# Rotating the query of each head without exchanging its rope rows first

**Profiler page.** The page is one execution under the profiler, slowest core; times in us unless marked ns, Lnnn a source line. Parts: engine busy times, 40 slices in busy tenths (PEclk is TensorE's granted clock), DMA queues, the critical chain, the costliest instruction groups (busy, mean ns, idle before and its releaser), DMA issues.

```text
span 1515.0 us, 35638 instructions
## 1 busy us (share of the span) xinstructions
PE 1271.1 (84%) x12848; PEld 773.5 (51%) x12848; DVE 1088.8 (72%) x1826; ACT 980.5 (65%) x1901; POOL 776.5 (51%) x408
## 2 busy tenths in 40 slices
PE   6797887878888887999985788888888878789996
PEld 4444555555555555445553455554555555544553
DVE  6547788787888787245577778887888788724555
ACT  6448788788888887111126878888888888711111
POOL 2108899896767665000012767766676676500000
PEclk9659999999999999999998999999999999999999
DMA  7559788888887778600100887877888687860000
GB/s 272 156 191 166 150 178 160 166 179 157 155 157 150 153 137 148 190 1 15 69 22 22 149 150 149 160 142 145 157 154 157 130 160 150 148 191 2 15 14 28
DMA packets 631411, 196.62 MB, mean 130 GB/s; under 512 B 612800, under 2 KB 618048, under 8 KB 630464
## 3 DMA queue, kind: packets, MB, share of 16 engines
q1 hardware_dynamic: 631360, 195.94, 61.9%
HBM read 37.36 MB, written 7.50 MB: 30 GB/s over the span
## 4 chain that ended last, share of the span: by engine, by line
issue 32%; PE 24%; DVE 18%; POOL 14%; ACT 11%; DMA 1%; DVEq 0%; POOLq 0%; ACTq 0%; SPq 0%
DVE nmax L948 8%; PE ps L1271 7%; ACT ps L714 5%; ACT work L721 4%; DVE work L1004 4%; POOL work L504 3%; POOL work L506 3%; PE ps L1256 3%; PE ps L1260 3%; PE ps L1259 3%; POOL work L510 3%; POOL work L508 3%; PE ps L1222 1%; PE ps L1218 1%; DVE big L988 1%
## 5 line engine op out<-in xcount | busy, mean ns | idle before, releaser
L948 DVE TENSOR_REDUCE nmax<-ps 128x1 f32<-128x1024 f32 (+7 forms) x512 | 366.7, 748 | 122.0 <-PE ps L1260 121.4
L714 ACT ACTIVATE ps<-ps,nmax 128x1024 f32<-128x1024 f32 (+7 forms) x512 | 365.4, 715 | 84.4 <-DVE nmax L948 83.7
L1004 DVE SCALAR_TENSOR_TENSOR work<-ps,work 128x1024 f16<-128x1024 f32 (+1 forms) x320 | 357.1, 1116 | 55.7 <-ACT work L721 46.8
L721 ACT ACTIVATE work<-ps 128x1024 f16<-128x1024 f32 (+1 forms) x320 | 300.1, 938 | 37.3 <-ACT ps L714 3.0
L1256 PE MATMUL ps<-akT,work 128*128 128x512 f16 (+3 forms) x768 | 254.0, 331 | 68.1 <-DVE work L1004 51.8
L503 POOL TENSOR_TENSOR work<-work,sin_d 64x1024 f32<-64x1024 f32 x62 | 146.1, 2356 | 305.3 <-DVE work L968 218.3
L1259 PE MATMUL ps<-akT,work 128*128 128x512 f16 (+3 forms) x768 | 252.4, 329 | 0.0
L1260 PE MATMUL ps<-akT,work 128*128 128x512 f16 (+3 forms) x768 | 252.4, 329 | 0.0
L1300 PE MATMUL ps<-lat,work 128*128 128x64 f16 x2304 | 238.3, 194 | 9.6 <-DMA work<-work 4.4
L1302 PE MATMUL ps<-lat,work 128*128 128x64 f16 x2304 | 238.5, 194 | 0.0
L1301 PE MATMUL ps<-lat,work 128*128 128x64 f16 x2304 | 238.5, 194 | 0.0
(11 more groups left out here) (157 smaller groups left out, 2126.6 us busy)
## 6 DMA issues: line engine op xcount, KB each, us to landing
work<-work SPq DMA_TRANSPOSE x640, 3.2
big<-in_x SPq DMA_DIRECT2D x4, 1024.0 KB, 6.5
big<-in_wot SPq DMA_DIRECT2D x8, 512.0 KB, 4.6
work<-in_wot SPq DMA_DIRECT2D x8, 512.0 KB, 4.8
work<-in_x SPq DMA_DIRECT2D x8, 512.0 KB, 5.0
work<-split_weights SPq DMA_DIRECT2D x2, 2048.0 KB, 13.8
out<-work SPq DMA_DIRECT2D x8, 512.0 KB, 2.8
work<-split_weights SPq DMA_DIRECT2D x2, 1184.0 KB, 8.1
```

Of the source, the lines that this page charges most:

```text
L714: ins = act.activation(scores_of(e)[:, lo:hi], scores_of(e)[:, lo:hi], ACT.Exp, bias=nmax[:, k:k + 1], accum_out=rsum[:, a, i:i + 1])
L721: act.activation(parts[j][:, 0:cols], scores_of(e)[:, 0:cols], ACT.Copy, scale=PSCALE).then_inc(hi_ready, 1)
L948: ins = dve.tensor_reduce(nmax[:, k:k + 1], scores_of(e)[:, lo:hi], AX_X, ALU.max, negate=True)
L1004: dve.scalar_tensor_tensor(out=parts[j][:, cols:2 * cols], in0=scores_of(e)[:, 0:cols], scalar=PSCALE, in1=parts[j][:, 0:cols], op0=ALU.mu ...
```

**Old kernel.**

| what | value |
|---|---|
| median of 3 runs | 1520.8 us |
| profiled execution: time, span | 1516.89 us, 1515.0 us |
| TensorE matmuls busy | 1271.1 us (84%) |
| VectorE busy | 1088.8 us (72%) |
| ScalarE busy | 980.5 us (65%) |
| GpSimd busy | 776.5 us (51%) |
| ScalarE's exponentials, L714: idle before them | 84.4 us, 83.7 of it for VectorE's maxima, L948 |
| GpSimd on one head, start of L503 to end of L510 | 565.09 to 576.36 us |
| ScalarE's exchange, L688; VectorE's, L968 | 1.05 us; 0.69 us each |
| start of ScalarE's copy of a query, L682, of two successive heads | 561.40 us, 576.78 us |
| granted clock of TensorE | 0.947 of full |

**Computes.**

```python
def _apply_rope(x, cos, sin):
    x1 = x[..., 0::2]
    x2 = x[..., 1::2]
    r1 = x1 * cos - x2 * sin
    r2 = x1 * sin + x2 * cos
    return jnp.stack([r1, r2], axis=-1).reshape(x.shape)

q = _rms_norm(x @ wq_a.T, q_norm_w) @ wq_b.T
q_pe = _apply_rope(q_pe, cos[None, :, None, :], sin[None, :, None, :])
scores = (jnp.einsum('bshd,bthd->bhst', q_nope, k_nope) + jnp.einsum('bshd,btd->bhst', q_pe, k_pe)) * scale
probs = jax.nn.softmax(scores, axis=-1)          # causal
out = jnp.einsum('bhst,bthd->bshd', probs, v).reshape(b, s, NH * V_DIM)
return out @ wo.T
```

**Modification.** ScalarE's exchange goes. GpSimd multiplies the high half of the copied query by its sines and writes the product into the low half's rows of `qv`, as soon as the copy is there; VectorE's exchange becomes a product of the low half, read out of PSUM and scaled, with its sines, written into the high half's rows. The sines are those of the source rows, whose sign is opposite, so the last step subtracts. GpSimd keeps five operations, with one more wait on its own steps, and waits for VectorE's product only before the third. TensorE may write the query's bank again only after VectorE's product as well as ScalarE's copy. The first head of each batch is rotated by VectorE as before.

```diff
--- before.py
+++ after.py
@@ -498,15 +498,16 @@
 
             rows = slice(ROPE, P)
             pool.wait_ge(q_ready, n)
-            pool.wait_ge(q_swapped, n + 1)
+            pool.wait_ge(q_copied, n + 1)
+            pool.tensor_tensor(qv[a][LOW_HALF, :], qf[HIGH_HALF, :], sin_d[HIGH_HALF, :], ALU.mult).then_inc(q_step, 1)
+            pool.wait_ge(q_step, n * 4 + (1 - 4 * (b + 1)))
+            pool.tensor_tensor(qf[rows, :], qf[rows, :], cos_d[rows, :], ALU.mult).then_inc(q_step, 1)
             pool.wait_ge(q_swapped_dve, n - b)
-            pool.tensor_tensor(qv[a][rows, :], qv[a][rows, :], sin_d[rows, :], ALU.mult)
-            pool.tensor_tensor(qf[rows, :], qf[rows, :], cos_d[rows, :], ALU.mult).then_inc(q_step, 1)
-            pool.wait_ge(q_step, n * 3 + (1 - 3 * (b + 1)))
-            pool.tensor_tensor(qf[rows, :], qf[rows, :], qv[a][rows, :], ALU.add).then_inc(q_step, 1)
-            pool.wait_ge(q_step, n * 3 + (2 - 3 * (b + 1)))
+            pool.wait_ge(q_step, n * 4 + (2 - 4 * (b + 1)))
+            pool.tensor_tensor(qf[rows, :], qf[rows, :], qv[a][rows, :], ALU.subtract).then_inc(q_step, 1)
+            pool.wait_ge(q_step, n * 4 + (3 - 4 * (b + 1)))
             pool.tensor_tensor(qh[a][:, :], qf[:, :], one.broadcast_to([P, SEQ]), ALU.mult).then_inc(q_step, 1)
-            pool.wait_ge(q_step, n * 3 + (3 - 3 * (b + 1)))
+            pool.wait_ge(q_step, n * 4 + (4 - 4 * (b + 1)))
             pool.tensor_tensor(ql[a][:, :], qf[:, :], qh[a][:, :], ALU.subtract).then_inc(q_ready, 1)
 
         def split_latents(t, g):
@@ -682,11 +683,6 @@
             act.activation(qf.rearrange("p (h s) -> p h s", h=2), ps[:, bank:bank + 2, :], ACT.Copy,
                            scale=1.0 / WSCALE).then_inc(q_copied, 1)
 
-        def exchange(n, a):
-
-            act.wait_ge(q_copied, n + 1)
-            act.activation(qv[a][LOW_HALF, :], qf[HIGH_HALF, :], ACT.Copy).then_inc(q_swapped, 1)
-
         def first_query(b):
 
             act.wait_ge(q_ready, b * NH)
@@ -705,7 +701,6 @@
             if kind == "Q":
                 if not last:
                     query(head_no(b, p + 1, a), 2 * (e % SLOTS))
-                    exchange(head_no(b, p + 1, a), a)
                 return
             j, cols = ring_of(e), width_of(e)
             act.wait_ge(max_ready, s_no(b, p, e) + 1)
@@ -738,7 +733,6 @@
                 entry(b, p, first, e, last)
                 if first and e == 0:
                     query(b * NH + 1, FIRST_BANK[1])
-                    exchange(b * NH + 1, 1)
                 if e in SUMS_AT["act"] and not first:
                     turn_sums(b, p - 1, SUMS_AT["act"].index(e))
 
@@ -952,7 +946,7 @@
 
             rows = slice(ROPE, P)
             for n, (c, count, swapped, ready) in enumerate(((1, b + 1, half_swapped, half_ready),
-                                                            (0, b * NH + 1, q_swapped, q_ready))):
+                                                            (0, b + 1, q_swapped, q_ready))):
                 rotate_chain.start(b * 2 + n)
                 cols = slice(c * BANK, (c + 1) * BANK)
                 dve.wait_ge(swapped, count)
@@ -962,10 +956,13 @@
                 rotate_chain.step(dve.tensor_copy(qh[0][:, cols], qf[:, cols]))
                 dve.tensor_tensor(ql[0][:, cols], qf[:, cols], qh[0][:, cols], ALU.subtract).then_inc(ready, 1)
 
-        def exchange(n, a):
+        def cross_sine(n, a, bank):
 
             dve.wait_ge(q_copied, n + 1)
-            dve.tensor_copy(qv[a][HIGH_HALF, :], qf[LOW_HALF, :]).then_inc(q_swapped_dve, 1)
+            dve.scalar_tensor_tensor(
+                out=qv[a][HIGH_HALF, :].rearrange("p (h s) -> p h s", h=2), in0=ps[LOW_HALF, bank:bank + 2, :],
+                scalar=1.0 / WSCALE, in1=sin_d[LOW_HALF, :].rearrange("p (h s) -> p h s", h=2),
+                op0=ALU.mult, op1=ALU.mult).then_inc(q_swapped_dve, 1)
 
         def invert(b, p, a):
 
@@ -1008,11 +1005,11 @@
             for e in range(NE):
                 largest(b, p, e)
                 if e == 0 and not first:
-                    exchange(head_no(b, p, 1), 1)
+                    cross_sine(head_no(b, p, 1), 1, 2 * (Q_SLOT[1] % SLOTS))
                 if e == 1 and first:
-                    exchange(head_no(b, p, 1), 1)
+                    cross_sine(head_no(b, p, 1), 1, FIRST_BANK[1])
                 if e - 1 == Q_SLOT[0] and not last:
-                    exchange(head_no(b, p + 1, 0), 0)
+                    cross_sine(head_no(b, p + 1, 0), 0, 2 * (Q_SLOT[0] % SLOTS))
                 if e:
                     low_part(b, p, e - 1)
                 if e == INVERT_AT[1] and not first:
@@ -1235,6 +1232,7 @@
                     pe.wait_ge(lo_ready, s_no(b, of, before) + 1)
                 elif not (last and e >= SLOTS):
                     pe.wait_ge(q_copied, head_no(b, of + 1, ENTRIES[before][1]) + 1)
+                    pe.wait_ge(q_swapped_dve, head_no(b, of + 1, ENTRIES[before][1]) - b)
             elif e == 0:
                 pe.wait_ge(q_copied, b * NH + 1)
             elif b == 0:
@@ -1287,6 +1285,7 @@
             if first and e == 0:
                 pe.wait_ge(lat_made, (b + 1) * NGROUP)
                 pe.wait_ge(q_copied, b * NH + 2)
+                pe.wait_ge(q_swapped_dve, b * NH + 1 - b)
             if e == HEAD_START[a] and not (first and b == 0):
                 pe.wait_ge(o_ready, p * 2 + (a + b * NH - 1))
             if e == HEAD_START[1] and not first:
```

**Forecast.** The prediction took the seam between heads, with GpSimd's rotation loop almost without slack, as the bound. From 1520.8 us it took off 24 us for GpSimd and added 9 us for VectorE: about 1505 us, between 1486 and 1526 us.

**Effect.** Run time went up by 1.3%.

| | before | after |
|---|---|---|
| median of 20 runs each | 1514.57 us | 1534.59 us |
| lowest to highest | 1494.73 to 1528.21 us | 1514.49 to 1542.54 us |
| profiled execution: time, span | 1516.89 us, 1515.0 us | 1542.54 us, 1540.7 us |
| mean granted clock in it | 0.947 | 0.918 |

The ratio is 1.0133, with a 95% interval of 1.0094 to 1.0171. The profiled execution of the changed kernel was its slowest; a second profile of it, further down, shows the same pattern.

What follows compares the result with a forecast made beforehand.

Steps and rivals of the forecast that it cites:

- faster by over 1%: Whole kernel: chance 0.52, against 0.37 for within 1% and 0.11 for slower by over 1%.
- GpSimd's late rotation held up every second seam: Seam between heads: GpSimd starting about 2.6 us earlier removes the wait at every second seam, 24 us over 31 pairs.
- GpSimd was the releaser: Seam at 561 us: GpSimd's last subtraction, some 0.8 us late, released TensorE's first score product, though the row names VectorE.
- The price of 0.79 us a pair: Every second seam: loss removed by GpSimd's earlier start, the mean of nine waits, times 31 pairs, 24 us.
- ScalarE's exchange was worth nothing: ScalarE's 1.05 us exchange: dropping it gains nothing, since ScalarE waited there for VectorE's maximum anyway.
- VectorE's product costs about 0.3 us in a pair: VectorE's copy becomes a product 0.54 us longer; after idle time of 0.64 and 0.17 us, 9 us shows in all.
- The strongest way to the other side: GpSimd's lateness is absorbed elsewhere and VectorE's 0.54 us is paid 62 times, 33 us, giving about 1554 us.
- TensorE would not wait for the bank that this product holds: Query's bank: held until VectorE's product ends, about when TensorE comes back to it, so nothing was counted.

Runs made afterwards that it cites:

- the eight traces compared: Second-batch traces: kernel before; changed kernel; it with six, eleven, twenty memsets, an extra GpSimd product, VectorE's copy, that copy with GpSimd waiting; full-clock pairs 29.96 to 30.62 us.

**Why the prediction was wrong.**

The prediction was 1505 us, range 1486 to 1526 us, with faster by over 1% as the likeliest outcome. The kernel took 1534.59 us against 1514.57 us, 1.0133 times as long.

**The main cause is TensorE's clock.** In every head TensorE waits 1.7 to 2.0 us for VectorE's low part before it projects a query. In some heads the granted clock falls to half (1.2 GHz) at just that query, the ten products take 4.0 us instead of 2.3 us, and ScalarE and VectorE wait behind them, which costs the head up to 1.7 us. Before the change this happened in 16 of 58 heads, after it in 36 and, in a second profile, in 35. With seven products that nobody reads put ahead of each query, so that TensorE was not idle there, the clock stayed at 1.00. The kernel before then took 1494.69 us and the changed one 1477.23 us. The 58 heads fell from 909.1 to 887.1 us before and from 931.9 to 874.1 us after. So the clock costs 22.0 us before and 57.8 us after, 35.8 us more, against which the change gains 13.0 us: together the 22.8 us by which the heads got longer. Taken from the 1514.57 us of 20 runs, a gain of 13.0 and a loss of 35.8 us give 1537.4 us, against the 1534.59 us measured.

**That GpSimd's late rotation held up every second seam** (24 us, less 9 us for VectorE) **was right, in mechanism and nearly in size.** ScalarE and TensorE waited for the end of GpSimd's rotation 26 and 18 times before the change and once each after it, and the full-clock pair, two heads with their queries at full clock, went from 30.52 to 30.17 us. With the clock held in both kernels the gain is 13.0 us in 58 heads, where the prediction had 24 - 9 = 15 us for all. That GpSimd was the releaser, although the row of TensorE's first score product named VectorE, fits this. The price of 0.79 us a pair was read from ScalarE's waits for GpSimd and not from TensorE's at the seam (0.31 us in the row at 561.45 us), so that it came near is in part luck: early against late start of GpSimd, with a copy on VectorE in both, measured 29.96 against 30.62 us, 0.66 us a pair or 20 us for 31 pairs.

**That ScalarE's exchange was worth nothing fits.** With that exchange gone, a copy on VectorE and GpSimd waiting for it as before, the kernel took 1510.53 us, ratio 1.0003 (0.9936 to 1.0069), and its full-clock pair was 30.62 us, no shorter than the 30.53 us before the change.

**That VectorE's product costs about 0.3 us in a pair was right at full clock, and not the whole of its cost.** The product took 1.22 us against 0.69 us; with a copy put back in its place the full-clock pair shortened by 0.21 us, and that is rather a lower bound, as GpSimd's work beside it stretched the copy to 0.79 us in the median and 2.87 us at most. But the kernel with the copy also had 26 of 58 queries at half clock instead of 36, and its heads were 15.0 us shorter in sum (916.9 against 931.9 us). The Trainium skill, "VectorE: DVE Perf Modes", section "Why PSUM operands drop a tier", says that an fp32 operation with an operand in PSUM runs at the basic rate; the trace agrees, with 1.22 us for a product out of PSUM against 0.69 us for a copy of the same 1024 elements in SBUF, but no run here separates the place of the operand from the kind of operation. The strongest way to the other side that the prediction named, VectorE's 0.54 us paid 62 times (33 us), was not what happened: with the clock held the changed kernel is the faster one. That TensorE would not wait for the bank that this product holds was right, too: no wait in the trace names it.

**The step that failed is the one that is not in the sum:** it took a seam's gain at full clock and added it up over all heads, as though the clock of the query were a given. What the runs showed in its place is 35.8 us more lost to the clock. The rows for it were in the trace of before:

```profile
541.75 0.39 PE L1271 MATMUL ps<-akT,wq0h 128*128 128x512 f16 x1 [1.97 <-DVE work L1004]
...
573.96 0.39 PE L1271 MATMUL ps<-akT,wq0h 128*128 128x512 f16 x1 [1.97 <-DVE work L1004]
```

The query at 541.75 us ran at a granted clock of 0.58 after an idle time of 1.97 us, and the one at 573.96 us at 1.00 after the same 1.97 us. In the 7.9 us ahead of each, idle time included, TensorE was busy for the same 5.47 us. So neither the idle time nor the work just ahead of it decides alone. That the moment at which the wait comes decides fits this, and a change of every head's length moves all these moments; no run tested it by itself. The Trainium skill, "TensorE: Matmul & The Clock Gate", section "What's actually happening", says that the clock follows how busy the array was of late, and that what watches it runs on by itself and is not restarted with the kernel; the trace agrees, as 1.00 and 0.58 after equal idle times are what such a watch would give, but it does not show it.

**Why the falls doubled is open in part.** It is not the length of the full-clock pair alone: with 20 memsets on VectorE that pair was 30.5 us, as before the change, and 33 of 58 queries still ran at half clock (1543.83 us). The memsets lengthened the half-clock pair as well (33.88 against 33.50 us), and up to 7 queries in a row ran at half clock instead of 3. The kernel before has a full-clock pair of 30.53 us and a half-clock pair of only 33.43 us, since GpSimd's lateness delays a fast query's head and hides in part behind a slow query: a slow query costs 1.22 us there at the seam where GpSimd is late, and 1.68 us after the change. That both lengths count fits the eight traces compared (it was read from them afterwards), but was not tested. An attempt to restore the lateness alone, by one more operation on GpSimd, gave 12 of 27 queries at half clock in the second batch against 15 after and 8 before the change, and overloaded GpSimd in the first batch (1554.37 us).

The starting point hid some of the miss: the prediction counted from 1520.8 us, the median of 3 runs, and the median of 20 was 1514.57 us. From there the same sum gives 1499.6 us.

**What to carry to other kernels.**

Where TensorE idles once in every turn of a loop and then has a burst of products on the path, look at the granted clock of that burst in many turns before anything is added up: if like idle times end sometimes at full and sometimes at half clock, the average turn holds a share of each, and a change to the turn can shift that share by more than it gains. Products that nobody reads, put into the idle time, took the question away here and were worth 22 us in the kernel before and 57 us in the changed one. Compare two such kernels also with the clock held in both; otherwise a step that is right looks wrong.

**What the runs showed of the hardware.**

- After an idle time of TensorE of 1.68 or 1.97 us, a little after a shorter one of 0.5 to 0.7 us, the granted clock fell from 2.4 to 1.2 GHz at the query in some turns and stayed in others (16 falls in 58 turns before the change, 36 after it). The seven products that nobody reads, put ahead of each query, left gaps of 0.17 and 0.46 us ahead of the query, and in the heads counted the clock did not fall. The gaps are in these rows of the changed kernel with those products (line 1230):

```profile
540.40 0.39 PE L1272 MATMUL ps<-akT,wq0h 128*128 128x512 f16 x1 [0.17 <-DVE work L1001]
...
553.64 1.67 PE L1230 MATMUL ps<-akT,wq 128*128 128x512 f16 x7
...
555.77 0.39 PE L1272 MATMUL ps<-akT,wq0h 128*128 128x512 f16 x1 [0.46 <-DVE work L1001]
```

- The falls are no noise. Two profiles of the changed kernel, taken at different times, have 36 and 35 of 58 queries at half clock, in the same order in the first batch. Both had the low clock in the stretch ahead of the heads (0.64 from 30 to 100 us in each).
- GpSimd's product takes 2.35 us for 32 rows of 1024 elements (after the change) as for 64 rows (before it): writing only half the rows saved nothing.
- Memsets of one column, 59 ns each by the profile, overlap: six in a row take 0.10 us from the first start to the last end, twenty 0.3 us. They lengthened the full-clock pair by some 0.2 us and by 0.35 us.
- VectorE's copy of 32 x 1024 f32 from SBUF to SBUF took 0.69 us where GpSimd waited for it (all 31 in the second batch before the change) and up to 2.87 us (median 0.79 us) where GpSimd's products ran beside it (the changed kernel with a copy in place of VectorE's product), and GpSimd's cosine product had a median of 2.69 us there instead of 2.36 us. VectorE's product out of PSUM, beside the same GpSimd work, took 1.22 us all 62 times, and GpSimd's stayed at 2.36 us.
